# Values in HBM stored by column modulo 4, and the keys of a tile ordered by column: a windowed attention and expert kernel

### What is the reference?

```python
# x: (4, 56, 56, 256) fp32; 8 heads of 32; a 7x7 window around each pixel, padded by 3 with zeros
q = _ln_c(x) @ wq.T + bq; k = _ln_c(x) @ wk.T + bk; v = _ln_c(x) @ wv.T + bv
k_unf, v_unf = _unfold(k), _unfold(v)             # the 49 neighbours of each pixel
logits = jnp.einsum('ndhw,ndkhw->nkhw', q, k_unf) * scale
attn = jax.nn.softmax(logits, axis=1)
x = x + (jnp.einsum('nkhw,ndkhw->ndhw', attn, v_unf) ... @ wo.T + bo)
# then a feed-forward layer of 8 experts on LayerNorm(x), the best two of each token, added to x
```

### What was edited?

`v_pad` becomes an array of rows, of 4 residues of the column modulo 4, of 16 columns of that residue. For one row and one column of the 10x10 patch, the values of the 14 tiles of a band are then neighbours in HBM: 14 x 1 KB. A DMA now loads one column of the patch for its 10 rows, and partition 10c + r holds row r and column c (before it was 10r + c). The keys are read in the same order, so the innermost step of that read is one row of `k_pad` (59 values), where it was one value; the mask is built in that order on the host. A row of `v_pad` has 64 places where it had 59, and the zeros at its sides are stored by 4 DMAs of 1 KB runs in place of 2 of 3 KB runs; each of the 5 DMAs for rows of zeros covers 64 places in place of 59, from as many partitions.

```diff
-        v_pad = nc.dram_tensor("v_pad", [FLAT, C], F32).ap()
+        VI = NT + 2
+        VROW = QS * VI
+        VROWS = NIMG * (H + HALO) + HALO
+        v_pad = nc.dram_tensor("v_pad", [VROWS, QS, VI, C], F32).ap()
...
-                    n0 = PROWS // 2
-                    sp.dma_start(bass.AP(vt, 0, [[PW * C, n0], [1, HALO * C]]), zero_sb[0:n0, :]).then_inc(v_pads_stored, 16)
-                    sp.dma_start(bass.AP(vt, n0 * PW * C, [[PW * C, PROWS + 1 - n0], [1, HALO * C]]),
-                                 zero_sb[0:PROWS + 1 - n0, :]).then_inc(v_pads_stored, 16)
-                    for count in due(v_pads_stored, 32, sp):
+                    n0 = VROWS // 2
+                    for lo, hi in ((0, n0), (n0, VROWS)):
+                        for at in (VI * C, (VI - 1) * C):
+                            sp.dma_start(bass.AP(vt, lo * VROW * C + at, [[VROW * C, hi - lo], [VI * C, HALO], [1, C]]),
+                                         zero_sb[0:hi - lo, :].rearrange("p (a c) -> p a c", a=HALO)).then_inc(v_pads_stored, 16)
+                    for count in due(v_pads_stored, 64, sp):
                         sp.wait_ge(v_pads_stored, count)
                     for n in range(NIMG + 1):
-                        sp.dma_start(bass.AP(vt, n * (H + HALO) * PW * C, [[HALO * C, PW], [1, HALO * C]]),
-                                     zero_sb[0:PW, :]).then_inc(v_pads_stored, 16)
+                        sp.dma_start(bass.AP(vt, n * (H + HALO) * VROW * C, [[HALO * C, VROW], [1, HALO * C]]),
+                                     zero_sb[0:VROW, :]).then_inc(v_pads_stored, 16)
...
                             sp.dma_start(
-                                bass.AP(v_pad.tensor, v_at + ((2 * h + r) * PW + HALO) * C, [[C, W], [1, C]]),
+                                bass.AP(v_pad.tensor, v_at + (2 * h + r) * VROW * C, [[C, NT], [VI * C, QS], [1, C]]),
                                 v_sb[r * W:(r + 1) * W, b.parity, h, :]).then_inc(v_stored[b.parity], 16)
...
-                    for r in range(KS):
-                        sp.dma_start(v_win[KS * r:KS * r + KS, b.parity],
-                                     bass.AP(v_pad.tensor, w_at + r * PW * C, [[C, KS], [QS * C, NT], [1, C]])
+                    for c in range(KS):
+                        sp.dma_start(v_win[KS * c:KS * c + KS, b.parity],
+                                     bass.AP(v_pad.tensor, w_at + ((c + 1) % QS * VI + (c + 1) // QS) * C,
+                                             [[VROW * C, KS], [C, NT], [1, C]])
                                      ).then_inc(v_window_loaded[b.parity], 16)
...
-                                keys = bass.AP(k_pad[:].tensor, row + (g * KFLAT + 2 * QS * pair + QS * t), [[G * KFLAT, P], [PW, KS], [1, KS]])
+                                keys = bass.AP(k_pad[:].tensor, row + (g * KFLAT + 2 * QS * pair + QS * t), [[G * KFLAT, P], [1, KS], [PW, KS]])
...
-    kr, kc = _np.divmod(_np.arange(KK), KS)
+    kc, kr = _np.divmod(_np.arange(KK), KS)
```

More of the change, by code:

```diff
@@ L426, in _ @@
             sp.dma_start(id_sb[:], ident).then_inc(weights_loaded, 16)
-            n_vz = 16 * (2 + NIMG + 1)
+            n_vz = 16 * (4 + NIMG + 1)
             def load_second(e, done):
@@ L477, in body @@
                         sp.wait_ge(v_kept, count)
-                    v_at = (b.row(NB) + HALO) * (PW * C)
+                    v_at = (b.row(NB) + HALO) * (VROW * C) + C
                     for h in range(2):
@@ L494, in body @@
                         sp.wait_ge(values_weighted, count)
-                    w_at = b.row(NB) * (PW * C)
-                    for r in range(KS):
-                        sp.dma_start(v_win[KS * r:KS * r + KS, b.parity],
-                                     bass.AP(v_pad.tensor, w_at + r * PW * C, [[C, KS], [QS * C, NT], [1, C]])
+                    w_at = b.row(NB) * (VROW * C)
+                    for c in range(KS):
+                        sp.dma_start(v_win[KS * c:KS * c + KS, b.parity],
+                                     bass.AP(v_pad.tensor, w_at + ((c + 1) % QS * VI + (c + 1) // QS) * C,
+                                             [[VROW * C, KS], [C, NT], [1, C]])
                                      ).then_inc(v_window_loaded[b.parity], 16)
```

### Where does the old version spend its time?

How to read it: one execution, slowest core, us unless ns; L and a number is a source line. 1 busy time by engine, 2 the same in 40 slices (tenths; PEclk the granted TensorE clock), 3 DMA queues, 4 the chain that set the end, 5 groups by cost and what they waited for, 6 DMA issues and landing times.

```text
span 2017.1 us, 71635 instructions
## 1 busy us (share of the span) xinstructions
PE 1777.3 (88%) x25216; PEld 1531.5 (76%) x25217; DVE 1102.5 (55%) x4030; ACT 924.4 (46%) x3389; POOL 1128.9 (56%) x1166
## 2 busy tenths in 40 slices
PE   2678888999898879998998987399999999999996
PEld 2467677777777767777776766399999999999996
DVE  3245565766666656666765664454444544545443
ACT  1344444555445444545554553344444444444443
POOL 0244565766666655666665765455555555555454
PEclk8787998999999989889998996699999999999998
DMA  2686776767676676677766664577777778777774
GB/s 86 112 135 130 130 142 126 150 142 151 134 144 141 136 135 120 143 146 142 145 145 121 152 138 93 183 157 160 158 163 155 164 158 161 164 157 163 158 162 80
DMA packets 248061, 286.59 MB, mean 142 GB/s; under 512 B 23961, under 2 KB 212697, under 8 KB 247536
## 3 DMA queue, kind: packets, MB, share of 16 engines
q1 hardware_dynamic: 206528, 228.02, 51.3%
q0 software_dynamic: 41280, 55.11, 18.0%
HBM read 200.36 MB, written 85.19 MB: 142 GB/s over the span
## 4 chain that ended last, share of the span: by engine, by line
DMA 32%; PE 27%; issue 18%; DVE 8%; POOL 7%; SPq 5%; ACT 2%; POOLq 1%; DVEq 0%; ACTq 0%
DMA out<-f_y,f_id 20%; DMA v_win<-v_pad 6%; PE ps_s L603 5%; PE ps_o L629 4%; DMA slots<-xn,pos 4%; PE ps_vy L703 4%; PE ps_vy L663 3%; PE ps_qk L564 3%; PE ps_t L613 2%; POOL out L1280 2%; PE ps_qk L571 2%; PE ps_vy L687 2%; DMA v_pad<-v_sb 2%; SPq L497 2%; DVE w L927 1%
## 5 line engine op out<-in xcount | busy, mean ns | idle before, releaser
L1280 POOL DMA_INDIRECT out<-f_y,f_id x212 | 345.8, 1631 | 350.5 <-DMA out<-f_y,f_id 278.3
L1208 POOL TENSOR_TENSOR s_sb<-s_sb,rs 128x300 f32<-128x300 f32 x336 | 195.1, 581 | 406.9 <-DVE rs L969 404.1
L1083 ACT ACTIVATE s_sb<-ps_s,mx 128x100 f32<-128x100 f32 x784 | 264.3, 347 | 316.5 <-DVE mx L957 308.9
L730 PE MATMUL pf_h<-f_xT,f_w 128*128 128x256 f32 x1696 | 386.1, 381 | 3.6 <-DMA f_w<-in_W 2.5
L730 PEld LDWEIGHTS pf_h<-f_xT,f_w 128*128 128x128 f32 x1696 | 315.5, 191 | 43.7 <-DMA f_w<-in_W 2.9
L629 PEld LDWEIGHTS ps_o<-pT,v_win 100*32 100x32 f32 x12544 | 149.7, 116 | 184.2 <-issue 114.6
L629 PE MATMUL ps_o<-pT,v_win 100*32 100x16 f32 x12544 | 183.7, 189 | 110.1 <-issue 38.9
L1041 DVE CAST f_hh<-f_h 128x512 fp32r<-128x512 f32 x212 | 105.1, 496 | 314.6 <-ACT f_h L1170 313.1
L1170 ACT ACTIVATE f_h<-pf_h,b_sb 128x256 f32<-128x256 f32 x424 | 178.2, 471 | 184.2 <-PE pf_h L730 102.9
L1247 POOL DMA_INDIRECT slots<-xn,pos x224 | 221.1, 987 | 58.4 <-issue 53.0
L957 DVE TENSOR_REDUCE mx<-ps_s 128x3 f32<-128x300 f32 x336 | 133.4, 397 | 210.7 <-PE ps_s L603 210.1
(11 more groups left out here) (134 smaller groups left out, 3718.1 us busy)
## 6 DMA issues: line engine op xcount, KB each, us to landing
v_win<-v_pad SPq DMA_DIRECT2D x560, 140.0 KB
f_w<-in_W SPq DMA_DIRECT2D x106, 512.0 KB, 4.2
f_x<-slots SPq DMA_DIRECT2D x106, 272.0 KB, 2.9
x_in<-in_x SPq DMA_DIRECT2D x56, 224.0 KB
v_pad<-v_sb SPq DMA_DIRECT2D x224, 56.0 KB
x_res<-in_x SPq DMA_DIRECT2D x56, 224.0 KB
out<-x_sb SPq DMA_DIRECT2D x56, 224.0 KB
slots<-xn,pos POOLq DMA_INDIRECT x224
```

Of the source, the lines that this page charges most:

```text
L730: mm = pe.matmul(pf_h[2 * n.parity + half][:, k, :], f_w1[:, n.slot(4), c, P * hc:P * hc + P], f_xT[:, n.parity, c, :], start=(c == 0), st ...
L1083: mm = act.activation(s_sb[:, kb, t, :], ps_s[kb % 2][:, t], ACT.Exp, bias=mx[:, kb, t:t + 1], accum_out=sm[:, kb, t:t + 1])
L1208: pool.tensor_tensor(s_sb[:, kb, 0:n, :], s_sb[:, kb, 0:n, :], rs[:, kb, 0:n].unsqueeze(2).broadcast_to([P, n, KK]), ALU.mult).then_inc(pr ...
L1280: pool.indirect_dma_start(out, bass.IndirectOffsetOnAxis(ap=f_id[:, i.slot(4), h, :], axis=0), f_y[:, i.parity, h, :], None, compute_op=AL ...
```

### What were the times without the change?

| | us |
|---|---|
| median of 3 runs | 2030.17 (2022.35 to 2030.23) |
| the profiled execution's own time | 2018.91 |
| its span | 2017.1 |
| PE busy | 1777.3 (88%) |
| DVE busy | 1102.5 (55%) |
| ACT busy | 924.4 (46%) |
| POOL busy | 1128.9 (56%) |
| HBM traffic over the span | 142 GB/s |

### What was expected?

In the bands TensorE was taken to set the pace while inputs come in time, the value window sometimes coming last. The sum was 2030 - 40 (waits) - 10 (clock, sends, stores) - 11 (start) = 1969, stated as 1967 us, within 1895 to 2035.

### What happened to the run time?

The kernel now needs 4.8% more time.

| | before | after |
|---|---|---|
| median, 10 runs each | 2027.2 us (2017.4 to 2038.0) | 2127.55 us (2111.9 to 2157.1) |
| ratio, 95% interval | | 1.0482 (1.0447 to 1.0516) |
| span of the profiled execution | 2017.1 us | 2120.2 us |
| PE busy | 1777.3 us | 1899.8 us |
| first and last start of a weighting matmul | 77.4, 1246.9 us | 67.2, 1348.1 us |

The change made the kernel 4.8% slower. The last row splits the 103.1 us between the spans: the start is 10.2 us shorter, the bands take 1280.9 us in place of 1169.5 (+111.4, or 2.0 us a band), and the experts' part behind them 772.1 in place of 770.2. A line of the kernel after is 4 or 5 numbers higher than the same line before: 481 became 485, 497 became 501, 603 became 608, 629 became 634, 663 became 668.

A forecast was written before the change was run, and what follows sets the result against it.

The forecast's parts named there:

- its load should shrink by at least a third: Bands: a band's 1.43 MB window load shrinks through longer runs, 2.5 us of 16 engines, and 4 to 5 of 14 us wait.
- 40 of the 61 us: Bands: the faster window load ends most of TensorE's 53 us of waits at the first weighting matmul, counted as 40 us.
- The price of 56 ns per 1000 bytes: Queue 1 in the experts' part, 2 KB packets mixed in: 56 ns per KB, against 84 in the bands.
- The reading of the waits: First weighting matmul, 100 to 1150 us: 14.0 us wait for the window by name, 38.9 us unnamed taken as same loads.
- 40 and 10 us: Bands: 40 us from ended waits, 10 us by estimate from less lower-clock time and less crowded sends and stores of tokens.
- The clock: Bands: shorter gaps leave TensorE less time at its lower clock, part of an estimated 10 us gain.
- The start: SyncE's zero-row issue of 11.25 us should spread from 64 partitions; second band's values stored about 11 us earlier than 51.4 us.
- The strongest way to be slower: Score matmuls: strided key read halves their rate, +200 us over 56 bands, about 2165 us; chance 0.13.
- a slower read may hide: Score matmuls: a record takes 64 ns, 153 cycles for 100 values, so slower key reads may hide; reason given for 0.13.
- sends of tokens as winners: Bands: sends and stores of tokens become less crowded, part of an estimated 10 us gain.

### Why was the prediction wrong?

It said 1967 us (1895 to 2035), faster with a chance of 0.77. Measured were 2127.55 us against 2027.2, 4.8% slower.

**The main cause.** The loss comes from the new place of the values in HBM, with the stores and loads that go with it, as long as each load writes ten adjacent partitions. It does not come from the keys alone: with that place alone (runs cut to 1 KB, keys by row) the kernel took 1.045 of the time before (1.034 to 1.055), and with keys by column alone 1.002 (0.998 to 1.007). The whole change with the keys put back by row still took 1.031 (1.023 to 1.039). TensorE's busy time would have misled here: it rose by 122.5 us, more than the span, but with keys by column alone it rose by 80.7 us and the kernel lost nothing. Where each load was spread over partitions at a step of ten, the new place cost nothing either: 0.906 of the time before (0.901 to 0.912) with it, 0.912 (0.907 to 0.917) at the old place.

**Which part of the new place costs the time is open.** The traces show three things.

- The sends of tokens. In the chain of waits of the changed kernel (100 to 1150 us) they have 14.2%, where they had 5.9%, and the first LayerNorm waited 123 us for them (100 to 1000 us), against 55 before. With the 14 KB runs cut to 1 KB it waited 48 us, and the kernel took 1.024 (1.017 to 1.031). So the long runs hold back the sends, and about half of the loss stays without that. With the new place alone this wait was 55 us, as before, and the loss 4.5% all the same.
- The window's load. In runs of 1 KB its packets took 110 to 115 ns at the new place, against 98 at the old, and with the new place alone the load has 22.1% of the chain, against 8.6% before. A pitch of 68 KB in place of 64 for a row of values did not help (112 ns, 1.037). These kernels leave 32 bytes unused behind each KB in SBUF, and no run shows what that does by itself.
- The issue of the stores. A band's four stores now scatter 56 columns over four residues, and SyncE issues each for 774 ns in place of 387, 1.6 us a band. They stand in a loop: a window lands, its band is weighted, later values are projected, stored, and land, and then a window is issued. But the loop spans two bands. Were it always tight, the issue would cost 0.8 us a band, by estimate 45 of the 111 us that the bands lost, and in some 50 bands TensorE waited for the window only 9 times before and 3 times after. In the chain of the changed kernel the issue has 0.11 us a band, where it had 0.13, and with the load spread an issue as long left the mean round from window to window as it was, 18.35 against 18.38 us.

No run put the short issue back alone. Nor do the runs order the keys' part once the place has changed: with 1 KB runs the kernel took 1.024 with keys by column and 1.045 by row, with 14 KB runs it took 1.048 and 1.031. These differences have opposite signs, and are left open.

**The step that failed: "its load should shrink by at least a third".** This carried 40 of the 61 us that the forecast took off. The price of 56 ns per 1000 bytes was taken from the experts' part, where 2 KB packets are mixed in, and the gain put down to the length of the runs. The window's bytes went only from 97.7 to 94.6 ns per KB when the runs went from 1 KB to 14 KB. What sets their rate is that a DMA writes ten adjacent partitions. With runs of 1 KB at the old place, one patch column per DMA into partitions c, c + 10, c + 20, ..., a packet took 60 ns and the kernel 0.912 (0.907 to 0.917) of the time before; one patch column per DMA into ten adjacent partitions had gained nothing. The Trainium skill, SBUF — State Buffer, in "Door 1: The DMA port swizzle", says that a DMA's bandwidth depends on how many of 16 ports its partitions reach, and that four neighbours share one. By that rule ten adjacent partitions reach three ports here and ten partitions at a step of 10 seven to nine; at the page's 27 GB/s a port that is, by estimate, 82 and some 190 to 245 GB/s. The trace agrees in direction and only roughly in size: 14,336 bytes in 1325 ns on each of ten engines is 108 GB/s, and spread, in 790 ns, 182 GB/s.

**The reading of the waits was half wrong.** Of 53 us of TensorE's waits, 14.0 us are put down to the window in the trace, and they did shrink, to 2.9. The other 38.9 us, unnamed, were taken to be the window's too. None of them stands at the first weighting matmul of a band, the only one that waits for the window, and they stayed, at 35.9 us. All of TensorE's 31 unnamed stops ended 1.3 to 1.8 us after a packet of instructions had landed, which points to late instructions. With the load spread over partitions those at the weighting went too (0.3 us from 100 to 1000 us, against 30.0), which suggests that the packets of instructions were held back behind the load's. So a load that is really faster was worth far more than forecast, 8.8% against the 2.5% of 40 and 10 us.

**The clock** was to give back part of 10 us. It did not: the granted clock was 0.92 before (100 to 1150 us) and 0.91 after (100 to 1250 us).

**The start** was right in size: 11 us were expected, the second band's values were stored nearly 9 us earlier, and the first weighting came at 67.2 us and not 77.4. The five rows of zeros from 64 partitions were issued in 3.3 us, where one of them had held SyncE for 11.25 us from 59 partitions.

**The strongest way to be slower had the right mechanism and the wrong consequence.** The strided key read was priced at 200 us if it halved the rate. It was real: 252 to 359 ns a record, PE busy 1899.8 us in place of 1777.3. At the old place of the values it cost 0.2% of the time, as it filled waits; with the window's load spread it cost 4.7 points (0.953 against 0.906). A step of 16 bytes between keys was as slow as 236 bytes (363 ns). The Trainium skill, SBUF — State Buffer, in "Door 1: The DMA port swizzle", says that accesses which each cross to a new 16-byte line pay a penalty; both steps bear it out. The argument that a slower read may hide because a record takes 153 cycles for 100 values failed: eight records in a row went from 0.51 to 0.85 us.

**What was left out.** The forecast counted nothing for the changed store pattern, though the diff shows it: `[C, W]` became `[C, NT], [VI * C, QS]`. It also counted sends of tokens as winners, and with 14 KB runs on the same engines they lost: the first LayerNorm waited 123 us for them, not 55.

### What carries over to other kernels?

Before making a DMA's runs longer, look at which partitions it writes: compare time per KB with a load of the same kernel that writes all partitions, and change the partitions first. Here one slice, `v_win[c:100:10]` for patch column c in place of ten adjacent partitions, was worth 8.8%, and 14 KB runs on top of it nothing that could be told apart (0.906 against 0.912, with a shorter start). Before putting an unnamed wait down to a DMA, check that it stands at the instruction that waits for that DMA. When a load waits for a store that waits for a load before, add up the whole loop, issue times included, see how many bands it spans, and see in how many it is tight. A slower engine can cost nothing while it has waits to fill, and most of its price once they are gone: here 0.2%, and then 4.7 points.

### What did the runs show of the hardware?

- Time per KB into ten adjacent partitions was nearly the same for runs of 1 KB at the old place and of 14 KB at the new (97.7 and 94.6 ns), and fell to 60 and 56 ns at a step of 10 partitions. In runs of 1 KB at the new place it was 110 to 115 ns.
- SyncE's issue time followed the pattern here, not the bytes. A 56 KB store took 387 ns with one step over its 56 columns and 774 ns with two; a 140 KB load took 354 ns into adjacent partitions and 749 ns into spread ones, in 1 KB runs both times. Here the second did no harm: the kernel with spread loads alone took 0.912 of the time before.
- An fp32 matmul whose moving operand is read at steps of 16 or 236 bytes took 363 and 359 ns for 100 columns, and 252 ns in runs of ten neighbours.
- With more work for TensorE in the bands the granted clock went up, from 0.92 to 0.96 (100 to 1150 us, keys by column alone).
- TensorE's unnamed stops followed packets of instructions: 31 of 31 ended 1.3 to 1.8 us after one had landed, and with the window's load spread over partitions they all but vanished.
